# Attention value products: two ticks' products in one run on every other tick, lag 3 to lags 2 and 3

## What was changed

On odd ticks TensorE now runs the value products of ticks p-3 and p-2, one after the other, behind the scores and side products. On even ticks it runs none. The number of products, waits and increments is the same. VectorE's division by the row sum uses the same constant `LAG` and looks at tick p-3 in place of p-4.

```diff
-LAG = 3
+LAG = 2
 RING = 4
...
                 side(first_side + 2)
-                q = p - LAG
-                with_v = not (first and q < 0) and not (last and q >= PAIR)
-                if with_v:
+                for q in (p - LAG - 1, p - LAG) if p % 2 else ():
+                    if (first and q < 0) or (last and q >= PAIR):
+                        continue
                     if q % HEAD == 0:
                         pe.wait_ge(v_in[q // HEAD % 2], (g + q // PAIR) * 16 + 16)
                     if q % 8 == 0 and not (first and q == 0):
                         pe.wait_ge(o_used, g * 8 + q // 8)
                     owner = low_on_dve(q % PAIR, last)
                     pe.wait_ge(lo_dve if owner else lo_pool, g * LOW_PAIR[owner] + low_count(q, last, owner))
                     times_v(q)
```

## What the kernel has to compute

```python
qkv = x @ W_w.T + W_b
Q, K, V = jnp.split(qkv, 3, axis=-1)
split_heads = lambda t: t.reshape(b, n, H, DH).transpose(0, 2, 1, 3)
q, k, v = map(split_heads, (Q, K, V))
scale = DH ** (-0.5)
dots = jnp.einsum('bhik,bhjk->bhij', q, k) * scale
attn = jax.nn.softmax(dots, axis=-1)
out = jnp.einsum('bhij,bhjk->bhik', attn, v)
out = out.transpose(0, 2, 1, 3).reshape(b, n, H * DH)
return out @ out_w.T + out_b
```

## Where the time went without the edit

| | before |
|---|---|
| median of 3 runs | 1478.6 us (1477.98 to 1478.81) |
| profiled execution: time, span | 1481.73 us, 1479.8 us |
| TensorE matmul (PE) busy | 1422.5 us, 96% |
| TensorE weight load (PEld) busy | 1087.5 us, 73% |
| GpSimd (POOL) busy | 1137.7 us, 77% |
| ScalarE (ACT) busy | 1088.1 us, 74% |
| VectorE (DVE) busy | 1049.4 us, 71% |
| mean granted TensorE clock | 0.98 |

### Profiler output for the unedited kernel

The page is one execution under the profiler, slowest core; times in us unless marked ns, Lnnn a source line. Parts: engine busy times, 40 slices in busy tenths (PEclk is TensorE's granted clock), DMA queues, the critical chain, the costliest instruction groups (busy, mean ns, idle before and its releaser), DMA issues.

```text
span 1479.8 us, 37795 instructions
## 1 busy us (share of the span) xinstructions
PE 1422.5 (96%) x16346; PEld 1087.5 (73%) x16346; DVE 1049.4 (71%) x1559; ACT 1088.1 (74%) x1196; POOL 1137.7 (77%) x589
## 2 busy tenths in 40 slices
PE   5798889999999999999999999999999999999988
PEld 2544567787777877887787777777777878777746
DVE  5754877777778777777777777777777777775333
ACT  1244578887787878787887788778877887789944
POOL 2324769897888788888988798879887988788655
PEclk8799899999999999999999999999999999999998
DMA  3000220211111020202020202020202020110000
GB/s 96 0 1 2 51 75 18 46 31 34 45 27 50 13 66 11 66 9 66 13 64 13 66 9 68 9 70 9 67 10 61 17 52 22 45 32 25 2 1 29
DMA packets 30805, 51.41 MB, mean 35 GB/s; under 512 B 8112, under 2 KB 14768, under 8 KB 30640
## 3 DMA queue, kind: packets, MB, share of 16 engines
q1 hardware_dynamic: 28272, 47.69, 12.9%
q10 hardware_dynamic: 2368, 1.32, 0.3%
HBM read 5.67 MB, written 1.05 MB: 5 GB/s over the span
## 4 chain that ended last, share of the span: by engine, by line
PE 84%; DVE 8%; POOL 4%; issue 2%; DMA 1%; ACT 0%; SPq 0%; ACTq 0%; POOLq 0%; DVEq 0%
PE ps L571 16%; PE ps L585 16%; PE ps L586 15%; PE ps L598 8%; PE ps L600 8%; PE ps L602 8%; DVE maxes L981 3%; POOL p_lo L1122 3%; PE ps L472 2%; PE ps L474 2%; PE ps L473 2%; PE ps L578 2%; PE ps L448 1%; PE ps L576 1%; PE ps L459 1%
## 5 line engine op out<-in xcount | busy, mean ns | idle before, releaser
L1122 POOL TENSOR_TENSOR p_lo<-p,p_hi 128x1024 f16<-128x1024 f32 x472 | 1009.5, 2145 | 193.0 <-ACT p_hi L796 179.5
L981 DVE TENSOR_REDUCE maxes<-ps 128x1 f32<-128x512 f32 x1024 | 693.2, 691 | 169.0 <-PE ps L571 161.1
L792 ACT ACTIVATE p<-ps 128x1024 f32<-128x1024 f32 x512 | 528.3, 1032 | 223.0 <-PE ps L586 222.6
L796 ACT ACTIVATE p_hi<-ps 128x1024 f16<-128x1024 f32 x512 | 525.8, 1027 | 0.0
L598 PEld LDWEIGHTS ps<-v_head,p_hi 128*128 128x128 f16 x4096 | 373.5, 96 | 128.2 <-issue 112.7
L598 PE MATMUL ps<-v_head,p_hi 128*128 128x65 f16 x4096 | 433.1, 194 | 2.8 <-POOL p_lo L1122 1.9
L600 PE MATMUL ps<-v_head,p_hi 128*128 128x64 f16 x4096 | 430.0, 195 | 0.0
L602 PE MATMUL ps<-v_head,p_lo 128*128 128x65 f16 x4096 | 427.3, 192 | 0.0
L585 PE MATMUL ps<-q,k 128*128 128x512 f32 x1024 | 425.3, 415 | 1.9 <-ACT p L781 1.9
L571 PE MATMUL ps<-k 128*128 128x512 f32 x1024 | 422.5, 416 | 3.4 <-DVE maxes L981 1.0
L586 PE MATMUL ps<-q,k 128*128 128x512 f32 x1024 | 403.6, 394 | 0.0
(11 more groups left out here) (129 smaller groups left out, 936.4 us busy)
## 6 DMA issues: line engine op xcount, KB each, us to landing
q<-k SPq DMA_DIRECT2D x64, 256.0 KB, 3.6
v_head<-v_all SPq DMA_DIRECT2D x16, 516.0 KB, 3.1
k<-k SPq DMA_DIRECT2D x64, 128.0 KB, 2.2
k<-q SPq DMA_DIRECT2D x64, 128.0 KB, 2.2
xT_sb<-in_xT SPq DMA_DIRECT2D x4, 256.0 KB, 7.2
wkq<-in_wkq SPq DMA_DIRECT2D x16, 64.0 KB, 2.2
out_xT<-xT_sb SPq DMA_DIRECT2D x4, 256.0 KB, 2.5
v_all<-in_wgu SPq DMA_DIRECT2D x2, 384.0 KB, 5.7
```

Of the source, the lines that this page charges most:

```text
L792: nc.scalar.activation(p32[:, p % RING, :], src, ACT.Exp, scale=DH ** -0.5)
L796: nc.scalar.activation(p_hi[:, p % RING, :], src, ACT.Exp, scale=DH ** -0.5).then_inc(hi_done, 1)
L981: ins = nc.vector.tensor_reduce(maxes[:, t, kb:kb + 1], src, AX, ALU.max).then_inc(aux_used, 1)
L1122: nc.gpsimd.tensor_tensor(p_lo[:, p % RING, :], p32[:, p % RING, :], p_hi[:, p % RING, :], ALU.subtract).then_inc(lo_pool, 1)
```

## On the chip

The edit cost 0.74% of the run time.

The changed kernel takes 1491.61 us (median of 5 runs, 1485.14 to 1492.86) against 1478.6 us before. The ratio is 1.0074, with a 95% interval of 1.0049 to 1.0098: slower by 0.7%. It compares the means of five runs each, 1489.96 and 1479.05 us, which are 10.9 us apart; the medians are 13.0 us apart. So the loss is 11 to 13 us. The profiled execution took 1492.86 us, with a span of 1491.0 us.

What follows compares the result with a forecast made beforehand. TensorE's own stream was taken to bound the attention. From 1478.6 us, 23 us saved on changes, 2 us given back in the last head and 3 us of waits gave about 1460 us, range 1453 to 1475.

Steps and rivals of the forecast that it cites:

- What bounds it: In the attention, TensorE is busy 299.71 of 300 us, so shortening its stream shortens the kernel unless another engine holds it up.
- The saving: On TensorE, about 256 changes from value products to float32 scores go, at 0.09 us each: 23 us.
- the last head: With no maxima to prepare, TensorE's ticks there let ScalarE set the pace, so 1 to 2 us of saving come off.
- what stands against it: Shorter lag: GpSimd's weight split and VectorE's rests may cost tenths of a microsecond in 16 heads: 3 us, up to 10.
- The rests: On odd ticks, the rest is ready only about 0.2 us before its value products want it.
- the strongest danger: Odd-tick rests 0.2 us late in every pair: 51 us of waiting outweigh 23, about 1500 us; chance of slower 0.13.

## Afterwards

### Why the prediction was wrong

The forecast was 1460 us in a range of 1453 to 1475, faster with a chance of 0.8. The kernel took 1491.6 us against 1478.6 us. The main cause of the loss is that TensorE now waits for answers of VectorE that value products used to hide.

**What bounds it.** It said that TensorE's own stream sets the time as long as no other engine begins to hold it up. That held before the change (299.71 us busy of 300). The condition is what failed: after it TensorE was busy 293.87 us of the same 300.

**The saving.** It said that every change from value products to float32 scores costs 0.09 us, so that 256 fewer save 23 us. The mechanism was right and the size of one change low: an undisturbed period of two ticks with four side products (the products between the scores, for row maxima, projections and outputs) fell from 4.46 to 4.32 us. At 0.14 us for 256 periods that would be some 36 us, an upper estimate: it takes this one kind of period for all, those of the last head included, which got longer. With the side products moved to where they are covered, in both kernels, pairing gained 14.3 us (1466.91 against 1481.21). So the total lies between about 14 and 36 us, and no run shows it more closely.

**The failed step: what stands against it.** It put 3 us, at most 10, on waits, and looked for them only at the rests `p_lo` (the low halves of the exponentials, formed by GpSimd and in a few ticks by VectorE) and at GpSimd's weight split. In the profiles TensorE's time without a matmul grew by 25.8 us (57.3 to 83.1). The main cause is that even ticks lost the value products that used to hide VectorE's answers to side products. TensorE then stood before the transposition of the negated maximum (8.9 us of time without a matmul from 300 to 1300 us), before a PSUM bank that VectorE had still to read after an output product (4.7 us) and before one of a projection (3.0 us); before the change its time without a matmul in this stretch was 0.9 us in all. Moving the last maxima one tick earlier brought the changed kernel from 1491.6 to 1480.9 us. Moving the output steps to odd ticks as well brought it to 1466.9 us. The same two moves without pairing were worth nothing (ratio 0.9997). The prediction gave VectorE's answers no term at all; what counted was the time from one product to VectorE's answer in the one tick that needs it, though VectorE was busy for only 71% of the span before.

**The rests.** It said that a rest is ready 0.2 us before it is wanted, and named 0.2 us of waiting in every pair of ticks, 1500 us in all, as the strongest danger. The total came near that by luck, as it came by another way: in the steady stretch TensorE is never without a matmul for GpSimd's rests. The rests do cost something in the last head, which took 62.94 us in place of 59.88, where the prediction took off only 1 to 2 us of saving. A lag of two alone, with value products in every tick, made the kernel 11.2 us slower, and half of that lay in the last head. Computing half of each rest gained 16 us more with the change than without it, some of it through VectorE, whose negated maximum whole rests delay.

**What stays open.** How the loss divides between VectorE's answers (24.7 us by the moves) and the rests (about 16 us) is not exact, since both experiments shorten the wait for the negated maximum. The moves and half rests were not tried together. Pairs with a lag of three and four were not tried, as they need a ring of more than four.

### What to carry to other kernels

Before you gather one kind of work into longer runs, list what that work hid: each dependent chain that leaves the engine and comes back, with the time of its round trip, not with the other engine's share of busy time. Look at the ticks that are unlike the rest (ends of heads, the last head); the steady period here gained 0.14 us where 0.09 was hoped for. When such a wait appears, moving the dependent steps to where cover is left can be enough: here it turned a ratio of 1.0074 into 0.9904.

### What was not expected of the hardware

A VectorE instruction over 128x16 elements (the negated maximum) took 754 ns in the median while GpSimd formed whole rests, and 174 ns when the rests were half as large. With the maxima one tick earlier its median was 1614 ns, most of the 2146 ns that one rest takes, but there TensorE was without a matmul for it in only one of 16 heads (1.4 us). In the changed kernel one of these instructions ran from 740.04 to 740.79 us, beside three rests on GpSimd:

```profile
736.53 6.45 POOL L1122 TENSOR_TENSOR p_lo<-p,p_hi 128x1024 f16<-128x1024 f32 x3 [0.29 <-ACT p_hi L796]
```

At a third of 6.45 us each, the second of these rests ends at about 740.83 us, as VectorE's instruction does.

The Trainium skill, "SBUF — State Buffer", section "Who interferes with whom", says that a `tensor_scalar` of VectorE can, when its operands allow it, run in a mode that takes the port pair shared with GpSimd, and that whoever comes second is blocked for the other's whole instruction. By that rule such a short instruction lasts as long as what is left of the rest. The durations of 174, 754 and 1614 ns agree with it, and so does the common end at 740.8 us; that the instruction ran in that mode is not shown, and no run here took GpSimd away altogether.
